# Moving the adds of twelve token tiles from VectorE to GpSimd in the first attention sequence

## The diff under test

The adds of tiles 4 to 15 leave VectorE's program and stand in GpSimd's, three tiles after the third product of each head group of the first sequence. Two new semaphores, `g_f1` and `g_f`, take the places that `v_c1` and `v_c` had for these tiles: between the two adds of a tile, before a fetch into a used buffer, and at VectorE's wait at the end of the first sequence. The other counts of `v_c` and `v_c1` are lowered by twelve.

```diff
@@ fetches of the first layer's outputs (SyncE)
                 if t >= 2 * TPS + 3:
-                    sp.wait_ge(v_c, t - 2)
+                    sp.wait_ge(g_f, t - 3 - 2 * TPS + 1)
                 place, s_ = first_outputs(t)
                 sp.dma_start(place, yt_v[:, t, :]).then_inc(s_, 16)
@@ end of a head group (VectorE)
-                        if first:
-                            for t in range(4 + 3 * gi, 7 + 3 * gi):
-                                combine(0, t)
-                            if gi == NHG - 1:
-                                dve.wait_ge(v_c, NT)
+                        if first and gi == NHG - 1:
+                            dve.wait_ge(g_f, NT - 2 * TPS)
@@ new function (GpSimd)
+                def combine_first(t):
+                    y, s_ = first_outputs(t)
+                    pool.wait_ge(s_, 16 * ((t - 2 * TPS) // 3 + 1))
+                    G.tensor_tensor(x[:, t, :], x[:, t, :], y[:, 0:HID], ALU.add).then_inc(g_f1, 1)
+                    pool.wait_ge(g_f1, t - 2 * TPS + 1)
+                    G.tensor_tensor(x[:, t, :], x[:, t, :], y[:, HID:2 * HID], ALU.add).then_inc(g_f, 1)
@@ end of a head group (GpSimd)
                         probabilities(c, 2)
                         if gi == 1 and not first:
                             rstd_ahead(b - 1)
+                        if first:
+                            for t in range(2 * TPS + 3 * gi, 2 * TPS + 3 * gi + 3):
+                                combine_first(t)
```

More of the change, by code:

```diff
@@ L347, in build @@
         v_c = sem("v_c")
+        g_f1 = sem("g_f1")
+        g_f = sem("g_f")
         g_c1 = sem("g_c1")
@@ L560, in _ @@
                 else:
-                    sp.wait_ge(v_c, NT + t // 2 + 1)
+                    sp.wait_ge(v_c, 2 * TPS + t // 2 + 1)
                 if t + NYG < NT:
@@ L1230, in combine @@
                 V.tensor_tensor(x[:, t, :], x[:, t, :], y[:, 0:HID], ALU.add).then_inc(v_c1, 1)
-                dve.wait_ge(v_c1, NT + t // 2 + 1 if f else t + 1)
+                dve.wait_ge(v_c1, 2 * TPS + t // 2 + 1 if f else t + 1)
                 V.tensor_tensor(x[:, t, :], x[:, t, :], y[:, HID:2 * HID], ALU.add).then_inc(v_c, 1)
```

## What the kernel has to compute

```python
x = L0_attn_hidden_states                       # 8 sequences x 256 tokens x 256, fp32
x = x + 0.5 * ffn(layernorm(x), ...)            # 8 experts, best 2 of each token, and a shared expert
x = x + attention(layernorm(x), ...)            # 16 heads, low-rank queries and keys, causal
x = x + 0.5 * ffn(layernorm(x), ...)
```

## Baseline

| | before |
|---|---|
| time, median of 3 runs | 808.11 us (807.18 to 808.77) |
| profiled execution: time, span | 806.32 us, 804.5 us |
| busy: TensorE / VectorE / ScalarE / GpSimd | 687.4 / 569.3 / 460.1 / 357.0 us |
| chain that ended last | PE 37%, issue 25%, POOL 18%, DVE 9%, DMA 5%, ACT 4% |
| 240 to 304 us | the first sequence's four groups |

### Profiler output for the unedited kernel

The page is one execution under the profiler, slowest core; times in us unless marked ns, Lnnn a source line. Parts: engine busy times, 40 slices in busy tenths (PEclk is TensorE's granted clock), DMA queues, the critical chain, the costliest instruction groups (busy, mean ns, idle before and its releaser), DMA issues.

```text
span 804.5 us, 17060 instructions
## 1 busy us (share of the span) xinstructions
PE 687.4 (85%) x4582; PEld 598.8 (74%) x4582; DVE 569.3 (71%) x1737; ACT 460.1 (57%) x1466; POOL 357.0 (44%) x456
## 2 busy tenths in 40 slices
PE   4696959998658979999999999999998986699991
PEld 3686849997546768878787778778887885699981
DVE  5877737777448886879786887878664576477756
ACT  3772226666226656767676776767775641366650
POOL 1754625555113333443454334534441256155546
PEclk9898979999889999999999999999999999799996
DMA  9415528742501100000000000000003224344428
GB/s 320 172 66 208 187 84 239 227 126 81 210 1 39 55 25 1 1 2 1 0 0 0 0 0 0 0 0 0 2 1 127 111 84 152 87 135 128 132 80 302
DMA packets 39095, 68.13 MB, mean 85 GB/s; under 512 B 9793, under 2 KB 27681, under 8 KB 37217
## 3 DMA queue, kind: packets, MB, share of 16 engines
q1 hardware_dynamic: 32208, 48.15, 19.1%
q0 software_dynamic: 6816, 19.15, 6.3%
HBM read 41.85 MB, written 28.63 MB: 88 GB/s over the span
## 4 chain that ended last, share of the span: by engine, by line
PE 37%; issue 25%; POOL 18%; DVE 9%; DMA 5%; ACT 4%; SPq 1%; POOLq 0%; DVEq 0%; ACTq 0%
PE B L435 9%; POOL prob L1828 8%; PE B L437 7%; PE B L436 7%; POOL xs_d L1753 5%; POOL qsb L1822 3%; PE B L672 2%; PE B L825 2%; DVE nmax L1609 2%; PE B L794 1%; DVE B L1608 1%; PE B L752 1%; DMA yg<-yt_d 1%; DMA small<-in_small 1%; PE B L715 1%
## 5 line engine op out<-in xcount | busy, mean ns | idle before, releaser
L1828 POOL TENSOR_TENSOR prob<-prob,rcp 128x512 f32<-128x512 f32 x96 | 98.9, 1041 | 166.8 <-DVE rcp L1614 166.8
L1097 ACT ACTIVATE prob<-B,nmax 128x128 f32<-128x128 f32 (+1 forms) x256 | 106.4, 433 | 38.0 <-DVE nmax L1609 38.0
L1785 POOL DMA_INDIRECT yt_d<-yb,dest x78 | 78.2, 1003 | 86.9 <-ACT yb L1029 77.2
L1753 POOL DMA_INDIRECT xs_d<-xn,slot x64 | 65.6, 1024 | 67.4 <-DVE slot L1328 36.6
L1609 DVE TENSOR_REDUCE nmax<-B 128x2 f32<-128x512 f32 (+1 forms) x96 | 66.4, 692 | 3.3
L1196 DVE TENSOR_TENSOR qtl<-B,qth 128x512 fp32r<-128x512 f32 x32 | 22.1, 690 | 62.5 <-ACT qth L1087 62.5
L435 PE MATMUL B<-we_h,rxh 128*128 x156 | 59.5, 381 | 3.5 <-issue 1.7
L435 PE MATMUL B<-gs_h,xh 128*128 128x352 f32 (+1 forms) x128 | 46.5, 363 | 18.3 <-DVE xl L1196 14.7
L1196 DVE TENSOR_TENSOR rxl<-B,rxh 128x256 fp32r<-128x256 f32 x78 | 33.1, 425 | 39.7 <-ACT rxh L1009 39.3
L825 PE MATMUL B<-ident,prob 128*128 128x128 f32 x384 | 56.5, 275 | 0.3 <-ACT pt L1105 0.3
L1097 ACT ACTIVATION_READ_ACCUMULATOR prob<-B,nmax 128x1 f32 x256 | 55.1, 215 | 0.0
(11 more groups left out here) (235 smaller groups left out, 2396.5 us busy)
## 6 DMA issues: line engine op xcount, KB each, us to landing
xs<-xs_d SPq DMA_DIRECT2D x78, 136.0 KB
yg<-yt_d SPq DMA_DIRECT2D x16, 256.0 KB, 4.4
we_raw<-in_we SPq DMA_DIRECT2D x4, 704.0 KB, 11.1
xs_d<-in_padrows SPq DMA_DIRECT2D x16, 136.0 KB
keep_d<-web SPq DMA_DIRECT2D x2, 1024.0 KB, 10.3
wo_raw<-in_wo SPq DMA_DIRECT2D x2, 1024.0 KB, 8.9
yg_kv<-yt_d SPq DMA_DIRECT2D x8, 256.0 KB, 2.9
web<-keep_d SPq DMA_DIRECT2D x2, 1024.0 KB, 11.2
```

Of the source, the lines that this page charges most:

```text
L1097: last = fn(prob[:, u, i * w:(i + 1) * w], B[u][:, i * w:(i + 1) * w], ACT.Exp, bias=nmax[:, u, i:i + 1], accum_out=rsum[:, u, i:i + 1])
L1753: G.indirect_dma_start(out=xs_d[:, :], out_offset=bass.IndirectOffsetOnAxis(slot[:, t, j:j + 1], 0), in_=xn[:, t, :], in_offset=None).then ...
L1785: G.indirect_dma_start(out=yt_d[:, :], out_offset=bass.IndirectOffsetOnAxis(dest[:, s % 4:s % 4 + 1], 0), in_=yb[:, s % NY, :], in_offset= ...
L1828: G.tensor_tensor(place, place, rcp[:, u, 0:nh].unsqueeze(2).broadcast_to([P, nh, 512 // nh]), ALU.mult).then_inc(g_n, 1)
```

## Forecast, written ahead of the run

It took the chain of waits through VectorE, where four groups' adds hold 9.9 us, as the bound; group terms -1.5, -2.45, +0.9 and +1.2 sum to -1.9 us, giving 806.3 us, 8 in 10 between 804.0 and 808.6.

## Timing with the edit

Change in run time: -0.24%.

The changed kernel took 806.05 us (median of 20 runs, 802.55 to 809.73) beside 808.25 us before (20 runs): ratio 0.9976, 95% interval 0.9965 to 0.9987, or 2.2 us less. The prediction was 806.3 us.

What follows compares the result with a forecast made beforehand.

Steps and rivals of the forecast that it cites:

- Group 0: End of the first sequence's head group 0: adds leave VectorE, two normalisations lose about 1.0 us; net -1.5 us.
- Group 1: First sequence's head group 1: nothing but PSUM work beside the adds, so their removal counts in full, -2.45 us.
- Group 2: First sequence's head group 2: nine latent VectorE operations get in about one per add, some 3.4 us later; net +0.9 us.
- Group 3: End of the first sequence's head group 3: VectorE waits for GpSimd's adds, ending near 294.9 us; net +1.2 us.
- 1.1 us apiece: Dependent GpSimd adds at 1.1 us each: group 3 +2.8, group 2 +2.5, kernel near 810 us; slower given 0.13.

## Review

### Why the prediction was right, and where its sum was not

The prediction said 806.3 us, 1.9 us below the time before; 806.05 us were measured beside 808.25. Its mechanism holds in the main: the adds stood in VectorE's program ahead of the next group's maxima and set the path there, and on GpSimd they come back as held-up VectorE operations and as a wait. The starts of VectorE's operations give the size. From attention's first low queries (VectorE's subtraction `qtl`, near the end of a head group and ahead of its adds) to the first mask of the second sequence, the kernel before took 56.50 us and the changed one 54.77: 1.73 us less, the main cause of the gain. With all the adds left out it took 48.54 us. So the adds had been worth 7.96 us, and moving them left 6.23 us of that on the path.

The prediction added up one term for each of the first sequence's four head groups. Three of the four were off, and their misses offset each other:

- **Group 0, forecast -1.5 us** (2.5 us of adds gone, 1.0 us lost by two normalisations beside GpSimd's adds): from the low queries to the next mask it fell from 3.64 to 1.69 us, and 0.23 us of that came back between this mask and the next low queries (9.50 to 9.73 us): -1.72. The two normalisations went from 0.73 to 1.16 us, 0.4 us more where 1.0 had been taken.
- **Group 1, forecast -2.45 us** (the whole length of its adds): it was -0.68 us. This is the term that failed most. It counted the adds in full because VectorE had no other work beside them that they could hold up, and did not ask what comes ready next: in the following group the first mask then waits 0.52 us for TensorE's first scores, and the second mask another 1.04 us for the second scores, as TensorE runs the next sequence's down-projections between the two. With only this group's adds put back on VectorE the stretch from its low queries to the key rotation grew by 0.67 us, and the second mask no longer waited. The kernel took 806.66 us then, 0.6 or 2.6 us above the two timings of the changed kernel, so that the time by itself does not decide. With no adds at all VectorE still waited 0.94 us there.
- **Group 2, forecast +0.9 us** (nine small operations on the latents held up by 3.4 us, one for each add, against 2.47 us of adds gone): the stretch from the key rotation to the next mask was 6.63 us before and 6.60 after, next to nothing. The nine were held by the adds, as forecast, but by 2.38 us (6.60 against 4.22 with no adds): five took 0.69 to 0.76 us, to the end of an add, but two started in the 0.08 us between the two adds of a tile and took 0.24 us. The 2.47 us of adds taken out pay for that and no more. With this group's adds put back on VectorE the stretch was 6.59 us.
- **Group 3, forecast +1.2 us** (a wait for GpSimd's last add): it was +0.70 us. VectorE sat idle for 3.35 us until GpSimd's last add; the six adds took 4.54 us where 5.0 had been taken. With VectorE waiting for only the two tiles that it reads next, the idle time vanished, the stretch fell by 3.11 us, and the kernel took 801.51 us.

The sum in the trace is -1.73 us against the forecast -1.9. That it fits is in part luck: group 1 gave 1.8 us less than forecast, groups 2 and 3 cost 1.4 us less, and group 0 gave 0.2 us more.

The Trainium skill (SBUF — State Buffer, "Who interferes with whom") says that VectorE and GpSimd share a port pair which one instruction holds whole, that `tensor_scalar` can take it in its two-port modes, and that a VectorE instruction with at most one SBUF input outside these modes does not contend. The traces agree: a 64-column `tensor_scalar` went from 0.25 to 0.72 us and ended 0.05 us behind the add that it met, while the statistics, with one SBUF input, kept 0.74 us beside the adds.

Outside this stretch, executions of one and the same kernel differ by more than the change: the changed kernel's two profiles have attention's first low queries at 238.34 and 240.77 us, and 8.86 and 10.45 us from the first mask of the second sequence to its first low queries, at granted clocks of 1.00 and 0.67. A second timing gave 804.02 us, ratio 0.9949 (0.9936 to 0.9962), outside the interval of the first. In that last stretch the clock goes with idle time of TensorE. Where VectorE did group 3's adds itself or waited for the last of them (six profiles: the kernel before, the changed one twice, and those with one group's adds put back), TensorE then stood idle for 2.5 to 3.2 us; in or right behind that idle time its clock fell to 0.50 in five of the six, and the stretch took 9.6 to 10.5 us. In the three other profiles (no adds at all, and the wait put off, by itself and with group 2's adds back on VectorE) TensorE was idle for no more than 0.6 us at a time, the clock stayed at 1.00, and the stretch took 8.8 to 8.9 us. So putting the wait off may be worth up to 1.6 us more than its 3.11 in an execution in which the clock would have fallen; this is an estimate from the lengths of that stretch.

How much of the gain beyond 1.73 us is the clock's stays open, and so does the time of group 2's adds: with them on VectorE the kernel took 2.4, 2.7 and, with the wait put off in both, 1.4 us longer, though the stretch that holds them was the same to 0.02 us. One difference is on record: between group 2's key rotation and the end of group 3 TensorE stood idle for 2.4 us at a time with these adds on VectorE, against 1.2 us at most with them on GpSimd, and in one of the four profiles with 2.4 us the clock fell to 0.50 behind it, which cost 0.9 us. That this is the cause is not shown.

### What to carry to other kernels

What taking work off a busy engine is worth is settled stretch by stretch: by what comes ready next once it is gone, by which of the engine's other operations meet the moved work, and by who waits for the moved work's end. Here 9.9 us of adds were worth 7.96 us on the path, and moving them gained 1.73 us. Where a wait covers more than the next reader needs, waiting for the part that it reads can be worth more than the move: 3.11 us here against 1.73.

### What the runs showed of the hardware

GpSimd's adds of 128x256 in fp32 run 0.76 us apart on average, 0.73 us each: the second add of a tile, which waits for the first by a semaphore, starts about 0.08 us behind its end, and the next tile's first add starts as the one before it ends. The prediction had held 1.1 us apiece possible. A VectorE `tensor_scalar` from SBUF to SBUF that met an add was held to its end, however small: a 128x2 one took 0.52 us in place of 0.17.

The Trainium skill (Perfetto Trace Analysis, "Optimizing Scalar/DVE Operations") warns that moving work between these two engines might not help, because they share an SBUF read port. Here that was so in group 2 (6.63 and 6.60 us), and not in group 0 (3.64 and 1.69 us).

TensorE's granted clock fell from 1.00 to 0.50 near 300 us in some executions and not in others of the same kernel, each time in or right behind an idle time of 2.5 to 3.2 us, at a cost of up to 1.6 us. An idle time of 3.1 us without a fall is on record too.
